# Graph network with an FP8 feed-forward layer: who makes u and the base of the first graphs, and in what order

### What does this kernel compute?

```python
def hypergraph_conv(x, adj, W, b):
    H = (adj != 0)                       # 512 x 512 mask
    w = first row of adj                 # per graph
    Dn, Be = 1 / (H @ w), 1 / H.sum(axis=1)
    m = Be * (H^T @ (x @ W.T))
    return Dn * (H @ m) + b

u = layernorm(x)
h = layer_norm(relu(hypergraph_conv(u, adj, W1, b1)), gamma, beta)
x = x + (hypergraph_conv(h, adj, W2, b2) + u)      # "base" is x + u + b2
x = x + ffn_in_fp8(layernorm(x), ffn_weight)
```

### What does the change do?

The load of b2 is issued right after that of b1 instead of after the feed-forward weight. GpSimd makes the base of graph 0 between u_lo of graph 0 and w2g in the first step, instead of after the last r_lo of that step. In the second step (n = 1) u of graph 2 is made by VectorE's make_u between h of tile 0 and h of tile 1; ScalarE makes u_hi of graph 2 straight from x with scale and shift, without reading u. u_low now also waits for u. On ScalarE the second step has its own order: m_hi of the second layer (m2_high) starts after the first relu, and the relu and r_hi of tiles 1 to 3 are woven between and behind the m2_high. VectorE's ffn_magnitude goes behind h of tile 3. VectorE's make_u, which graphs 0 and 1 used already:

```diff
--- before.py
+++ after.py
@@ -290,13 +290,13 @@
             sp.dma_start(w1_raw, W1.rearrange("(k p) d -> p k d", p=PART)).then_inc(w1_in, 16)
             fetch_x(1)
             sp.dma_start(b1_all[:, :], b1.partition_broadcast(PART)).then_inc(b1_in, 16)
+            sp.dma_start(b2_all[:, :], b2.partition_broadcast(PART)).then_inc(b2_in, 16)
             transpose_mask(0)
             sp.dma_start(w2_raw, W2.rearrange("(k p) f -> p k f", p=PART)).then_inc(w2_in, 16)
             sp.dma_start(gamma_row, gamma.partition_broadcast(PART)).then_inc(gamma_in, 16)
             sp.dma_start(beta_row, beta.partition_broadcast(PART)).then_inc(beta_in, 16)
             fetch_adj(1)
             sp.dma_start(ffn_raw.rearrange("p (k d) -> p k d", k=DT), ffn_w.rearrange("(k p) d -> p k d", p=PART)).then_inc(ffn_in, 16)
-            sp.dma_start(b2_all[:, :], b2.partition_broadcast(PART)).then_inc(b2_in, 16)
             fetch_x(2)
 
             def transpose_r(g, t):
@@ -360,6 +360,7 @@
                     nc.gpsimd.tensor_tensor(x_shift[:, :], x_neg_mean[:, :], x_rstd[:, :], ALU.mult).then_inc(x_shift_done, 1)
 
             def u_low(g):
+                pool.wait_ge(u_done, TILES * (g + 1))
                 pool.wait_ge(u_hi_done, g + 1)
                 wait(pool, p_psum, TILES * g)
                 nc.gpsimd.tensor_tensor(u_lo[:, :, :], u_of(g), u_hi[:, :, 0:D], ALU.subtract).then_inc(u_lo_done, 1)
@@ -429,6 +430,7 @@
             x_inverse_std(0)
             edge_weight_parts()
             u_low(0)
+            make_base(0)
             pool.wait_ge(w2_in, 16)
             pool.wait_ge(gamma_in, 16)
             nc.gpsimd.tensor_tensor(w2g, w2_raw, gamma_row.unsqueeze(1).to_broadcast([PART, DT, F]), ALU.mult).then_inc(w2g_done, 1)
@@ -464,11 +466,6 @@
                 if live(n):
                     for t in (1, 2, 3):
                         r_low(n, t)
-                if n == 0:
-                    base_first_half(0)
-
-                    pool.wait_ge(w2_done, 1)
-                    base_second_half(0)
                 if n > 0 and live(n + 2):
                     x_inverse_std(n + 2)
 
@@ -501,10 +498,17 @@
 
             def make_u(g):
                 act.wait_ge(x_shift_done, g - 1)
-                if g > 2:
-                    act.wait_ge(base_done, g - 1)
+                act.wait_ge(base_done, g - 1)
                 for t in range(TILES):
                     nc.scalar.activation(u_of(g)[:, t, :], x1[:, g, t, :], ACT.Identity, bias=x_shift[:, t:t + 1], scale=x_rstd[:, t:t + 1]).then_inc(u_done, 1)
+
+
+            def u_high_of_2():
+                act.wait_ge(x_shift_done, 1)
+                act.wait_ge(p_psum, TILES * 2)
+                for t in range(TILES):
+                    ins = nc.scalar.activation(u_hi[:, t, 0:D], x1[:, 2, t, :], ACT.Identity, bias=x_shift[:, t:t + 1], scale=x_rstd[:, t:t + 1])
+                ins.then_inc(u_hi_done, 1)
 
             def keep_binv(n):
                 act.wait_ge(binv64_done, TILES * (n + 1))
@@ -666,8 +670,22 @@
                 if live(n - 1):
                     xw_high(n - 1, 1)
                 if n == 1:
-                    make_u(2)
-                    u_high(2)
+                    u_high_of_2()
+                    relu(1, 0)
+                    m2_high(1, 0)
+                    r_high(1, 0)
+                    m2_high(1, 1)
+                    relu(1, 1)
+                    m2_high(1, 2)
+                    r_high(1, 1)
+                    m2_high(1, 3)
+                    for t in (2, 3):
+                        relu(1, t)
+                        r_high(1, t)
+                    negative_mean(1)
+                    square(1, 0)
+                    square(1, 1)
+                    return
                 if live(n):
                     relu(n, 0)
                     r_high(n, 0)
@@ -1011,7 +1029,6 @@
                     z_low(n, 1)
                 if n == 1:
                     x_statistics(2)
-                    ffn_magnitude()
                 if n == 2:
                     make_base_of_1()
                 if 3 <= n < 9:
@@ -1028,10 +1045,14 @@
                     xw_low_last(n - 1, 1)
                 if live(n):
                     make_h(n, 0)
+                if n == 1:
+                    make_u(2)
                 if live(n):
                     make_h(n, 1)
                     make_h(n, 2)
                     make_h(n, 3)
+                if n == 1:
+                    ffn_magnitude()
                 for j in range(TILES):
                     if live(n - 1):
                         m2_low(n, j)
```

### What did one profiled run look like?

One profiled execution on the slowest core, in us unless ns is written; L12 is line 12 of the kernel. 1 busy time (PEld: TensorE's weight loads), 2 busy tenths in 40 slices (PEclk: granted clock), 3 DMA queues, 4 the chain that ended last, 5 costly groups with the idle time before them and its releaser, 6 DMA issues.

```text
span 481.6 us, 9991 instructions
## 1 busy us (share of the span) xinstructions
PE 443.9 (92%) x3484; PEld 327.1 (68%) x3484; DVE 367.8 (76%) x1042; ACT 337.6 (70%) x725; POOL 360.8 (75%) x406
## 2 busy tenths in 40 slices
PE   4898799999999999999999999999999999848873
PEld 2465476777777777686868686868677776737652
DVE  5787587968686868787878787777777666688996
ACT  2684967787868687778787878777777858436850
POOL 4568788888888897979797979797979765214884
PEclk9999899999999999999999999999999999967998
DMA  6973736767666757494849393739353322100997
GB/s 257 280 175 90 207 57 184 125 204 104 154 154 159 148 140 169 128 179 116 182 86 222 84 212 78 187 70 190 61 148 51 82 40 58 30 1 0 186 229 286
DMA packets 112851, 66.37 MB, mean 138 GB/s; under 512 B 103952, under 2 KB 104848, under 8 KB 110752
## 3 DMA queue, kind: packets, MB, share of 16 engines
q1 hardware_dynamic: 111472, 60.97, 53.9%
q0 software_dynamic: 1296, 4.72, 5.2%
q10 hardware_dynamic: 32, 0.03, 0.0%
HBM read 27.43 MB, written 13.11 MB: 84 GB/s over the span
## 4 chain that ended last, share of the span: by engine, by line
PE 76%; DVE 9%; POOL 6%; issue 4%; ACT 2%; DMA 1%; SPq 0%; DVEq 0%; POOLq 0%; ACTq 0%
PE banks L1114 10%; PE banks L1241 6%; PE banks L1242 6%; PE banks L1185 5%; PE banks L1187 5%; PE banks L1186 5%; PE banks L1204 5%; PE banks L1168 5%; PE banks L1203 5%; PE banks L1169 5%; PE banks L1194 5%; PE banks L1195 5%; PE banks L1193 5%; DVE r_parts L1075 3%; POOL HT L484 1%
## 5 line engine op out<-in xcount | busy, mean ns | idle before, releaser
L417 POOL TENSOR_TENSOR r_parts<-h,r_parts 128x512 f16<-128x512 f32 x64 | 74.2, 1160 | 50.8 <-ACT r_parts L548 50.8
L1185 PE MATMUL banks<-w_hi,rT_hi 128*128 128x256 f16 x256 | 69.8, 273 | 2.5 <-DVE beta_w L923 1.3
L839 DVE SCALAR_TENSOR_TENSOR h<-banks,rows,b_all 128x512 f32<-128x512 f32 x64 | 47.7, 750 | 29.0 <-PE banks L1195 29.0
L1187 PE MATMUL banks<-w_hi,rT_lo 128*128 128x256 f16 x256 | 69.8, 273 | 0.0
L1186 PE MATMUL banks<-w_lo,rT_hi 128*128 128x256 f16 x256 | 69.8, 273 | 0.0
L1114 PE MATMUL banks<-u_hi,H 128*128 128x257 f16 x256 | 56.8, 280 | 1.0 <-POOL u_lo L365 1.0
L1241 PE MATMUL banks<-m_hi,HT 128*128 128x256 f16 x240 | 54.9, 277 | 2.2 <-DVE m_lo L844 2.2
L520 ACT ACTIVATE m_hi<-banks,rows 128x256 f16<-128x256 f32 x64 | 30.1, 474 | 37.8 <-DVE rows L780 37.8
L1114 PE MATMUL banks<-u_lo,H 128*128 128x256 f16 x256 | 55.4, 273 | 0.0
L1242 PE MATMUL banks<-m_lo,HT 128*128 128x256 f16 x240 | 54.9, 278 | 0.0
L1203 PE MATMUL banks<-rT_lo,H 128*128 128x256 f16 x240 | 53.3, 272 | 1.1 <-POOL rT_lo L413 1.1
(11 more groups left out here) (190 smaller groups left out, 1212.2 us busy)
## 6 DMA issues: line engine op xcount, KB each, us to landing
v<-in_adj_dram SPq DMA_DIRECT2D x16, 1024.0 KB, 6.4
x<-in_x_dram SPq DMA_DIRECT2D x16, 512.0 KB, 7.3
out_dram<-x SPq DMA_DIRECT2D x16, 512.0 KB, 7.9
out_dram<-x POOLq DMA_DIRECT2D x9, 512.0 KB, 7.0
v<-in_L_gnn_W_dram SPq DMA_DIRECT2D x2, 512.0 KB, 5.3
rT_hi<-r_parts SPq DMA_TRANSPOSE x64, 4.1
rT_lo<-r_parts SPq DMA_TRANSPOSE x64, 2.5
b_all<-in_L_gnn_b_dram SPq DMA_DIRECT2D x1, 256.0 KB, 7.4
```

The source lines that it names most:

```text
L417: nc.gpsimd.tensor_tensor(r_lo[:, t, :], h[:, t, :], r_hi[:, t, :], ALU.subtract).then_inc(r_lo_done, 1)
L1185: nc.tensor.matmul(dst, rT_hi[:, t, k, :], w2_hi[:, k, :], start=(k == 0), stop=False)
L1187: ins = nc.tensor.matmul(dst, rT_lo[:, t, k, :], w2_hi[:, k, :], start=False, stop=(k == FT - 1))
```

### How fast was the old version?

| what | us |
|---|---|
| median of three runs | 482.16 (481.29 to 482.64) |
| the profiled execution's own time / its span in the trace | 483.38 / 481.6 |
| TensorE busy (matmul) | 443.9 (92%) |
| VectorE / ScalarE / GpSimd busy | 367.8 / 337.6 / 360.8 |
| base of graph 0 on GpSimd, two halves (L371, L375) | 2.36 + 2.35 |
| granted TensorE clock, whole span / 50 to 60 us / 60 to 70 us | 0.978 / 0.88 / 0.95 |
| TensorE busy in 40 to 50 us / 50 to 60 us | 9.47 / 7.20 |

### Faster or slower?

The edit saved 0.77% of the run time.

| | before | after |
|---|---|---|
| median | 481.73 us (481.03 to 483.68, 6 runs) | 478.54 us (477.81 to 479.34, 6 runs) |
| span of the profiled execution | 481.6 us | 477.5 us |

The ratio is 0.9923, 95% interval 0.9908 to 0.9939: faster by 3.2 us. The forecast was 477.5 us, range 475.8 to 479.8. The profiled execution of before took 483.38 us, 1.6 us above the median of its runs, that of after 479.34 us, 0.8 us above its median, so the difference of the two spans is about a microsecond larger than that of the medians.

A forecast was written before the change was run, and what follows sets the result against it. The prediction took TensorE to bound the kernel. Second-step savings of 0.5 + 0.6 + 2.2 + 0.3 + 1.6 made 5.2 us; less half a microsecond, 481.6 us became 477.5 us, range 475.8 to 479.8.

The forecast's parts named there:

- What bounds: Whole kernel: TensorE bounds it, busy 443.9 of 481.6 us, so time saved ahead of the middle should reach the end.
- The base fits the gap: First step, GpSimd: graph 0's base, 4.7 us, just fits the 5.17 us gap ahead of gamma if b2 lands by about 12.6 us.
- way to slower: b2 sent ahead delays gamma and base, first step loses 3 us, slow stretch returns longer: about 484 us; chance of slower 0.05.
- slow stretch: Second step, 57.6 to 60.8 us: TensorE's matmuls start 0.21 us apart instead of 0.11, costing about 1.6 us more.
- The waits for xw_lo: Second step: TensorE stands still 0.53 and 0.57 us, because GpSimd makes graph 0's base ahead of the chain giving h_rstd.
- The third wait: Second step, before the first output matmul: TensorE waits 2.20 us for m_lo, put down to ScalarE's u, u_hi, relu and copies.
- m_hi one relu ahead: Second step, ScalarE: m_hi follows one relu, near 50.0 instead of 55.15 us, so outputs start near 52.5 us.
- half a microsecond: Taken off the gain for a slightly late base delaying w2g in the first step and r transposes with less lead in the third.
- the sum: Second step's gains: 0.5 + 0.6 + 2.2 + 0.3 + 1.6 is 5.2 us, for xw_lo, m_lo and slow matmuls.
- a second wait for m_lo: Second step: a further TensorE wait for m_lo, counted as 0.3 us of the gain.

### Why the prediction held, and where its steps failed

The main cause of the gain is the base of graph 0. Made on GpSimd from 37.95 to 42.8 us, it stood in front of the small inverse root h_rstd, and xw, ScalarE's u and u_hi of graph 2, the relu and the m_hi all followed from there. Moved alone into the gap of the first step, it took the kernel from 481.88 to 478.29 us (ratio 0.9923), as much as the whole change (0.9923, from 481.73 to 478.54 us). TensorE even starts its fourth step earlier with the base alone, at 81.80 us, than with the whole change, at 82.78 us: what the rest adds in the second step it gives back, and more, in the third.

- **What bounds, and that time saved early reaches the end: right.** In the kernel before, TensorE is busy for 299.97 of the 300 us from 80 to 380 us. From the start of the third step to the end the kernel before takes 420.1 us and that with the base alone 420.4 us.
- **The base fits the gap: right, with a small price.** It ran from 12.64 to 17.4 us, and w2g waited another 0.83 us for gamma. w2g started at 18.24 instead of 17.73 us and the second step 0.50 us later. In the other traces with b2 sent ahead the second step started at 28.86 to 29.41 us, in the two without at 28.94 and 28.95 us, so this price comes and goes with the landing. The prediction's way to slower, a first step longer by 3 us and a slow stretch that returns, did not come: the granted clock was 1.00 from 40 to 380 us.
- **The waits for xw_lo come from GpSimd: right.** With b2 and the base of graph 0 put back in their old places, and all else changed, they were 0.53 and 0.67 us again.
- **"The third wait comes from ScalarE": the step that failed as a cause of its own.** The prediction gave the 2.20 us wait for m_lo to u and u_hi on ScalarE and to the relu ahead of m_hi, beside the base and not behind it. ScalarE's queue did end it, but the queue also began late, for want of h_rstd. With the base moved and ScalarE untouched, the first m_hi came at 51.98 instead of 55.15 us and the wait was 0.55 us. With ScalarE's part changed and the base left in its old place, the first m_hi came at 52.03 us and the wait was 0.53 us. Either remedy takes away the same three quarters of the wait. All of the change but the base gave only 1.1 us (480.77 against 481.88 us), as it kept the two waits for xw_lo and lengthened the third step by 1.31 us.
- **m_hi one relu ahead: counted as part of the gain, in fact a loss.** The prediction had m_hi of tile 0 near 50.0 us, and it came at 50.47 us, after ScalarE had waited 1.03 us for TensorE. TensorE needed it only at 52.9 us. With the early base kept and the old order of relu and m_hi, the second step took the same 26.93 us, the third 25.08 instead of 26.40 us, and the kernel 477.19 instead of 479.04 us on the same chip.
- **What is given back in the third step: expected in the wrong place.** The prediction took off half a microsecond, partly for late transposes of r. TensorE waited for no transpose, but twice for xw_lo (0.62 and 0.56 us), and the third step was 1.31 us longer. With the 0.50 us of the first step 1.8 us were given back instead of 0.5. Behind the waiting m_hi stood r_hi of tile 0, so GpSimd made r_lo later and entered the third step at 58.03 us, with the old order at 56.26 us. With 2.1 us of GpSimd's work left out in the third step of the changed kernel, the waits went away and the kernel took 477.39 us.
- **The size of the waits: too small in the sum.** The sum took the printed idle times, 0.53, 0.57 and 2.20 us, and 0.3 us for a second wait for m_lo. By the starts of the matmuls they cost 0.68, 0.74, 2.37 and 0.19 us, and with the slow stretch, 1.7 us, that is the measured 5.66 us.
- **The slow stretch of TensorE, 1.6 us: gone in the trace; what it is worth by the medians is open.** It followed a wait of 2.20 us, at the lower of the two clock levels (1.2 instead of 2.4 GHz; granted clock 0.51 from 57.6 to 61.0 us), and none of the other kernels, whose single waits behind 40 us are 0.67 us or less, has a low level before the tail. But the profiled execution of before, which has it, took 483.38 us and its median is 481.73. The runs of before on one chip had spans of 481.3 and 481.6 us at a mean granted clock of 0.978 and of 479.4 to 479.6 us at 0.988. The mean alone does not tell whether a run has the stretch, as the trace with the early base and the old order has 0.978 too and no such stretch. Whether the median run of before has it stays open, as those runs left no trace. If it hasn't, that can be why the medians gain less than the spans: 3.2 against 4.1 us for the whole change, 3.6 against 4.5 us for the base alone, 1.1 against 3.0 us for all but the base.

The total came out 1.0 us above the forecast. The gain was forecast as 4.7 us and measured as 3.2 us; a part of that miss is hidden by the median of before, 482.16 us of three runs at the forecast and 481.73 us of six. That the total stayed in the range is in part luck: the second step gained more than the sum said, more was given back, and the wrongly assigned wait was removed all the same, by the base.

### What carries over to other kernels?

When several engines wait in turn, follow the chain back to the engine that started late; the engine named by the last wait may only pass on a delay, and shortening its queue and starting it earlier buy the same microseconds, not twice. An in-order queue that is given an operation ahead of its input holds up everything behind it, here for 1.03 us: put it forward only as far as its input is ready. After a bottleneck engine gains a few microseconds, compare when it will ask for each operand of the next step with when the others deliver, since they have not gained as much.

### What did the runs show of the hardware?

GpSimd and VectorE hold each other up, which had not been in the sum. In the third step of the changed kernel, GpSimd's timeline shows small operations on 128x4 elements; two of them, both of the kind that took 0.20 us in the second step, took 1.02 and 1.18 us:

```profile
64.86 1.03 POOL L388 TENSOR_TENSOR rows<-rows 128x4 f32<-128x4 f32 x1
65.97 1.02 POOL L390 TENSOR_TENSOR rows<-rows 128x4 f32<-128x4 f32 x1
67.07 1.18 POOL L399 TENSOR_TENSOR rows<-rows 128x4 f32<-128x4 f32 x1
```

They end just behind two operations of VectorE that read two SBUF tensors each, the base of graph 1:

```profile
65.72 1.22 DVE L760 TENSOR_TENSOR v<-v,b_all 128x1024 f32<-128x1024 f32 x1
66.97 1.23 DVE L762 TENSOR_TENSOR x<-x,v 128x1024 f32<-128x1024 f32 x1
```

The first of VectorE's ends at 65.72 + 1.22 = 66.94 us and the first of GpSimd's at 66.99; the second pair ends at 68.20 and 68.25 us. That is 0.82 + 0.98 = 1.8 us in the chain that TensorE then waits for. It is not what makes the wait new: in the third step of the kernel before, two small operations took 0.96 and 1.17 us instead of 0.20 us each, 1.7 us in all, and ended 0.05 and 0.06 us behind the same two of VectorE. With the early base and the old order, where TensorE has no wait in the third step, it was 0.78 and 1.17 us. L388 is not an example: that power took 1.03 us in the second step too. The Trainium skill, "SBUF — State Buffer", section "Who interferes with whom", says that a VectorE instruction with two SBUF inputs contends with a GpSimd instruction that reads SBUF, and that the later one is blocked until the first is done. These rows agree.

The other way round, one of VectorE's four tensor_scalar for u of graph 2 took 1.257 us where the median is 0.403, while GpSimd was making xw_lo. It was listed from 46.99 to 48.25 us, GpSimd's operation from 46.84 to 48.10 us. The four took 2.22 us instead of the predicted 1.4 us. It did not reach TensorE, which had no wait in that step behind 39 us. The same section of the Trainium skill has tensor_scalar among the operations that can take the shared port pair, and says that whoever issues first keeps it; the row agrees with that: GpSimd's started first, and VectorE's ended behind it.
